# Graph network, one-hots chunk by chunk and weights in pieces: one change to a tuned kernel

## The chip, the cores and the metric

One core of one Trainium2 chip (eight cores, of which the others are idle) runs the whole program. The time is the device time of one execution in microseconds, from the first to the last instruction of the program with what lies around them; the median of three runs is compared.

## The reference

Four graph layers over 1250 nodes of 512 features and 21250 edges sorted by destination (self loops included), each after a layer norm and a relu, each added to x:

```python
deg = max(segment_sum(ones, dst), 1)
h = relu(layernorm(x)); x = x + L0(h)   # mean over neighbours: h @ W_self.T + (S0 h / deg) @ W_neigh.T + b, layer norm
h = relu(layernorm(x)); x = x + L1(h)   # two graph convolutions with edge_weight, normed by degrees
h = relu(layernorm(x)); x = x + L2(h)   # m = relu([h[src], edge_attr] @ W1.T + b1) @ W2.T + b2, summed at dst,
                                        # then a gated unit (W_ih, W_hh), batch norm, + h
h = relu(layernorm(x)); x = x + L3(h)   # segment_sum(h[src] * edge_weight1, dst) @ W.T + b
```

L0, L1 and L3 use the edges only through three matrices over (source, destination): the counts, the sums of edge_weight and the sums of edge_weight1. L2 needs every edge by itself.

## The kernel before, in words

The nodes are 10 tiles of 128 rows. The program goes through these stages:

- **Sort** (to about 260 us): edges are ordered by the pair (source tile, destination tile), 100 cells, and by the destination tile. GpSimd scatters a small row for each edge into cell_rows (L657).
- **Build** (about 297 to 541 us): the three matrices are built from 272 chunks of 128 edges, CELL_CHUNKS, in 34 turns of TURN = 8 chunks. For each chunk ACT makes a one-hot of the sources (L833, L838, two chunks at a time). VectorE makes a one-hot of the destinations (`hots`, L1546, two chunks in one tensor_tensor with is_equal, iota against the destinations spread over the columns). GpSimd multiplies it by the two edge weights (`weights_turn`, L711, two chunks in one tensor_tensor of 128x512). PE multiplies the source one-hot by the three destination matrices in one matmul of 384 columns (`build_blocks`, L1128) into one of four PSUM banks, and VectorE adds the block to the cell of the three matrices (`add_block`, L1562) at a place that it loads into registers, eight places a turn (`table_values`, L1551). The one-hots of the destinations have eight slots: four in the arena, four in tiles. VectorE's order in a turn is: addition of chunk 2q, one-hots of a pair three pairs ahead, addition of chunk 2q+1. An addition also waits for the addition before it (semaphore block_added), since two may go to one cell.
- Beside the build GpSimd scatters edge features in columns of 128 edges into dst_rows (`scatter_column`, L703), one column in each turn after the second weighting, in rounds of COL = 8 columns whose indices it prepares twice a round (L690, L691). EARLY = 34 // 8 = 4 rounds lie beside the build. The other 17 rounds of 21 follow (`scatter_edges`), beside the layers L0 and L1. SP loads the features for each half round (`edge_turn`, L510) and, in the middle of the stores of p_rows (L578), waits for all scatters (L575) before it fetches the first rows of the edge stage (L569).
- **Layers L0 and L1** (to about 805 us), then the node part of L2's message, p2, which SP stores to p_rows (to about 838 us).
- **Edge stage** of L2 (about 839 to 1162 us): 184 chunks of 128 edges by destination tile, in turns of WIDE = 16, 11 turns and a half. SP fetches the edge rows by fours (`rows_turn`, L569), GpSimd gathers the rows of p2 for the sources (L770, its indices copied by fours, L757), PE turns the edge features (L1237), multiplies them by W1e (L1244) and sums messages over destinations with a one-hot from ACT (L1258 to L1261), ACT and VectorE split the relu into a high and a low part (L937, L1677) after VectorE's addition (`message`, L1670), and VectorE adds the sum of two chunks to its destination tile (`add_sums`, L1684). The place of each sum is in a table; VectorE loads the eight places of a turn into registers at its start (L1551).
- In the first six turns SP also issues a 1 MB load of one of the six weight blocks of the gated unit, wt_dram to gru_w (L584), behind the four fetches of a turn.
- **Gated unit and L3** (to the end): PE is busy nearly all the time. It waits for gru_loaded at L1284.

Each engine works its own list in order; semaphores tie them. `at_least` (L68) is a wait that is left out for values not above zero.

## Time and profile before

| | |
|---|---|
| median of 3 runs | 1502.49 us |
| lowest, highest | 1500.05, 1512.97 us |
| profiled execution | 1504.09 us |
| its span, first to last instruction | 1501.9 us |
| mean granted TensorE clock | 0.953 of full speed |
| busy: PE, VectorE, ACT, GpSimd | 1310.6, 985.9, 564.5, 720.6 us |

The profile is of one execution; its own time is 1.6 us above the median. Engines: PE is TensorE's matmul, PEld its weight load, DVE VectorE, ACT ScalarE, POOL GpSimd, SP SyncE. A name with q (DVEq, SPq) is the sequencer of that engine. L12 is line 12 of the kernel. Busy times overlap, so they don't add up to the span.

### The profile page before, as it was taken

How to read it: one execution, taken by the hardware profiler on the slowest of the kernel's cores; microseconds unless marked ns; L12 is line 12 of the kernel's file. 1: busy time of each engine (PE TensorE's matmuls, PEld its weight loads, DVE VectorE, ACT ScalarE, POOL GpSimd, SP SyncE). 2: the span in 40 equal slices, each digit the busy share in tenths (PEclk: the TensorE clock that was granted, in tenths of full speed). 3: DMA queues.
4: the chain of work that ended last, by engine and by line, in shares of the span. 5: the costliest groups of instructions: out<-in, count | busy, mean ns of one | idle time of the engine just before them, and what ended most of it. 6: DMA issues, size and time to landing. Idle time of an engine off the chain costs nothing.

```text
span 1501.9 us, 19546 instructions
## 1 busy us (share of the span) xinstructions
PE 1310.6 (87%) x4184; PEld 688.5 (46%) x4184; DVE 985.9 (66%) x1719; ACT 564.5 (38%) x1438; POOL 720.6 (48%) x873
## 2 busy tenths in 40 slices
PE   5859897098888898959998898999997999997998
PEld 2534443033333333448774444444443444443775
DVE  8887253088888898832384587888886566667432
ACT  0202310166666610121011477878886222222210
POOL 0677777677777726766761466666664000000000
PEclk9989999599999998979999999999999999999999
DMA  8932522200000053343224577666666000000220
GB/s 338 333 98 72 182 71 73 76 28 16 23 18 16 9 227 119 121 151 96 87 77 159 169 226 231 219 221 194 209 206 161 33 1 0 0 0 18 70 88 34
DMA packets 81189, 167.87 MB, mean 112 GB/s; under 512 B 15436, under 2 KB 37838, under 8 KB 77812
## 3 DMA queue, kind: packets, MB, share of 16 engines
q1 hardware_dynamic: 52996, 102.19, 19.9%
q0 software_dynamic: 25472, 59.97, 13.3%
q10 hardware_dynamic: 2672, 5.11, 1.1%
q8 instruction: 24, 0.39, 0.1%
q14 instruction: 25, 0.20, 0.0%
HBM read 115.97 MB, written 51.25 MB: 111 GB/s over the span
## 4 chain that ended last, share of the span: by engine, by line
PE 49%; issue 15%; POOL 12%; DMA 11%; DVE 11%; POOLq 1%; DVEq 1%; ACT 1%; ACTq 0%
PE pb L1046 20%; DMA arena<-p_rows,gidx 8%; POOL cell_rows L657 7%; PE pb L1128 6%; PE pb L1154 6%; PE pb L1314 5%; PE pb L1244 4%; DMA cell_rows<-tiles,gidx 3%; PE pb L1162 2%; POOL tiles L711 2%; PE pb L1032 2%; POOL arena L711 1%; DVE arena L1366 1%; PE pb L1258 1%; PE pb L1260 1%
## 5 line engine op out<-in xcount | busy, mean ns | idle before, releaser
L703 POOL DMA_INDIRECT dst_rows<-ering,gidx x168 | 173.9, 1035 | 100.4 <-issue 71.9
L770 POOL DMA_INDIRECT arena<-p_rows,gidx x184 | 190.8, 1037 | 63.6 <-issue 54.4
L657 POOL DMA_INDIRECT cell_rows<-tiles,gidx x168 | 168.9, 1005 | 68.0 <-issue 39.6
L1244 PE MATMUL pb<-arena 128*128 128x512 f32 x368 | 191.6, 604 | 3.5 <-ACT arena L930 3.5
L1562 DVE TENSOR_TENSOR arena<-pb,arena 128x384 f32 x272 | 150.1, 552 | 46.3 <-PE pb L1128 25.1
L1670 DVE TENSOR_TENSOR arena<-pb,arena 128x512 f32<-128x512 f32 x184 | 123.5, 685 | 53.5 <-DMA arena<-p_rows,gidx 41.3
L1046 PE MATMUL pb<-ws,tiles 128*128 128x512 f32 (+1 forms) x360 | 146.1, 553 | 11.7 <-ACT tiles L792 11.7
L1128 PE MATMUL pb<-arena 128*128 128x384 f32 x272 | 107.4, 520 | 50.1 <-POOL arena L711 47.8
L833 ACT ACTIVATE arena<-iota,free 128x128 f32<-128x128 f32 x272 | 94.2, 393 | 125.9 <-PE pb L1128 83.3
L1128 PE MATMUL pb<-tiles,arena 128*128 128x384 f32 x272 | 106.1, 513 | 23.4 <-POOL tiles L711 21.0
L1260 PE MATMUL pb<-high,low 128*128 128x512 f32 x138 | 97.7, 708 | 20.8 <-DVE low L1677 11.1
L1046 PE MATMUL pb<-arena,tiles 128*128 128x512 f32 x240 | 104.1, 593 | 0.0
L1046 PE MATMUL pb<-arena 128*128 128x512 f32 x240 | 103.8, 592 | 0.0
L1677 DVE SCALAR_TENSOR_TENSOR low<-arena,high 128x512 fp32r<-128x512 f32 x138 | 94.5, 685 | 7.8 <-ACT high L937 5.7
L937 ACT ACTIVATE high<-arena 128x512 fp32r<-128x512 f32 x138 | 85.7, 621 | 33.9 <-DVE arena L1670 32.0
L1046 PEld LDWEIGHTS pb<-ws,tiles 128*128 128x128 f32 x360 | 66.6, 193 | 68.7 <-issue 53.6
L1128 PEld LDWEIGHTS pb<-arena 128*128 128x128 f32 x272 | 42.4, 192 | 114.6 <-ACT arena L838 88.7
L1154 PE MATMUL pb<-arena 128*128 128x256 f32 x400 | 88.2, 380 | 2.0 <-DVE arena L1635 1.4
L711 POOL TENSOR_TENSOR arena<-arena,free 128x512 f32<-128x512 f32 x68 | 71.0, 1044 | 36.2 <-DVE arena L1546 32.8
L1154 PEld LDWEIGHTS pb<-arena 128*128 128x128 f32 x400 | 75.8, 190 | 16.0 <-issue 3.3
L1314 PE MATMUL pb<-parts 128*128 128x512 f32 x300 | 75.2, 409 | 8.3 <-DVE parts L1726 8.2
L1162 PE MATMUL pb<-ws,arena 128*128 128x512 f32 x160 | 73.8, 617 | 9.4 <-DVE tiles L1606 7.0
(258 smaller groups left out, 2134.7 us busy)
## 6 DMA issues: line engine op xcount, KB each, us to landing
dst_rows<-arena SPq DMA_DIRECT2D x6, 2046.0 KB, 17.5
ering<-in_edge_attr_dram SPq DMA_DIRECT2D x41, 256.0 KB, 3.0
arena<-adj SPq DMA_DIRECT2D x10, 640.0 KB, 4.0
arena<-dst_rows SPq DMA_DIRECT2D x24, 264.0 KB, 3.1
ws<-dst_rows SPq DMA_DIRECT2D x22, 264.0 KB, 2.9
arena<-in_x_dram SPq DMA_DIRECT2D x18, 256.0 KB, 9.4
arena<-in_L_gnn_W_hh_dram SPq DMA_DIRECT2D x3, 1024.0 KB, 8.6
wt_hh<-ws SPq DMA_DIRECT2D x3, 1024.0 KB, 8.0
```

The lines of the kernel that those rows point to most:

```text
L657: nc.gpsimd.indirect_dma_start(cell_rows[:, :], bass.IndirectOffsetOnAxis(gidx[:, SPAN * a + k:SPAN * a + k + 1], 0), cring[:, a, k], None ...
L703: nc.gpsimd.indirect_dma_start(dst_rows[:, :], bass.IndirectOffsetOnAxis(gidx[:, k:k + 1], 0), ering[:, k, :], None).then_inc(e_scattered[ ...
L711: nc.gpsimd.tensor_tensor(hot[:, :, 1:3], hot[:, :, 0:1].to_broadcast([P, 2, 2, P]), cellm[:, bass.ds(TURN * i + 2 * q, 2), 2:4].unsqueeze ...
L770: nc.gpsimd.indirect_dma_start(rows[:, k, :], None, p_rows[:, :], bass.IndirectOffsetOnAxis(gidx[:, k:k + 1], 0)).then_inc(g_landed[k], 16)
L1046: ins = nc.tensor.matmul(b[:, 0:wide], x[:, k], w[:, k], start=m == 0, stop=m == n - 1)
L1128: nc.tensor.matmul(pb[k % 4][:, 0:3 * P], ohs[:, k], ohd(k, 1).rearrange("p a m d -> p (a m d)"), start=True, stop=True).then_inc(block_do ...
L1154: ins = nc.tensor.matmul(b[:, 0:wide], blocks_of[:, s], rows_of[:, s, 0:wide], start=s == 0, stop=s == NT - 1)
L1244: nc.tensor.matmul(e_bank(k)[:], erowT[:, k % 4], w1e_sb, start=True, stop=True).then_inc(edge_mm, 1)
L1260: nc.tensor.matmul(sums, hot, high[:, k % 4], start=k % 2 == 0, stop=False)
L1314: ins = nc.tensor.matmul(b[:], a3[:, t % 2, left, k], h3[:, right, k], start=k == 0 and left + right == 0, stop=k == NT - 1 and left == 1)
L1562: vtt(cell, pb[k % 4][:, 0:3 * P].rearrange("p (m d) -> p m d", m=3), cell, ALU.add).then_inc(block_added, 1)
L1670: vtt(row, e_bank(k)[:], row, ALU.add).then_inc(msg_added, 1)
```

## The change

- Build, VectorE: `hots` goes, `hot` comes: a one-hot of one chunk by a tensor_scalar with the chunk's destinations as per-partition scalars, after every addition, for the chunk eight further on, in the slot whose chunk has just been added. It has no wait of its own. Before the first turn eight such one-hots are made, for three of two chunks before.
- Build, GpSimd: one weighting for four chunks (128x1024) in the place of two of two chunks each; two a turn. PE waits for it once in four chunks.
- Edge columns beside the build: one in every second turn, after the second weighting. EARLY = 34 // 16 = 2 rounds, so 19 rounds of 21 follow the build.
- Weights of the gated unit: the six blocks lie side by side in one DRAM tensor and are loaded in 48 pieces of 256 columns (128x256, 1 KB a partition), four before turn 1, then one behind each fetch of four chunks' rows in turns 1 to 10, and four at the end.
- Edge stage, VectorE: the place of each sum is loaded by itself in `add_sums`, ahead of the wait for the sum: 92 loads of one place, for 12 loads of up to eight places at the start of each turn.

```diff
--- before.py
+++ after.py
@@ -58,11 +58,14 @@
 EW = DE + 4
 LN_EPS = 1e-5
 BN_EPS = 1e-5
+GRU_PIECES = 48
+GRU_PIECE = 6 * KT * D // GRU_PIECES
 GROUP = 8
 WIDE = 2 * GROUP
 WHOLE = 3
 TURN = 8
-EARLY = CELL_CHUNKS // TURN // COL
+HALF = TURN // 2
+EARLY = CELL_CHUNKS // TURN // (2 * COL)
 
 
 def at_least(eng, semaphore, value):
@@ -84,7 +87,11 @@
 
     stored_blocks = ["w1h", "hh0", "hh1", "hh2", "w3"]
     wt_names = stored_blocks + ["m0", "m1", "m2"]
-    wt_dram = {n: nc.dram_tensor("wt_" + n, (P, KT * D), F32, kind="Internal").ap() for n in wt_names}
+    gru_names = ["m0", "m1", "m2", "hh0", "hh1", "hh2"]
+    gru_dram = nc.dram_tensor("wt_gru", (P, len(gru_names) * KT * D), F32, kind="Internal").ap()
+    wt_dram = {n: nc.dram_tensor("wt_" + n, (P, KT * D), F32, kind="Internal").ap() for n in wt_names if n not in gru_names}
+    for n, name in enumerate(gru_names):
+        wt_dram[name] = gru_dram[:, n * KT * D:(n + 1) * KT * D]
     c_dram = [nc.dram_tensor(f"c{k}", (P, D), F32, kind="Internal").ap() for k in range(3)]
     z_dram = nc.dram_tensor("z", (P, NT * D), F32, kind="Internal").ap()
     ys_dram = nc.dram_tensor("ys", (P, NT * D), F32, kind="Internal").ap()
@@ -557,7 +564,7 @@
             sp.dma_start(vec[:, 1], b_hh[D:2 * D].rearrange("(a f) -> a f", a=1).to_broadcast([P, D])).then_inc(vec2_loaded, 16)
             edge_t = dst_rows.rearrange("(p c) w -> p c w", p=P)
 
-            def rows_turn(i, n=WIDE):
+            def rows_turn(i, n=WIDE, between=None):
                 for q in range(n // 4):
 
                     at_least(sp, turned, WIDE * i + 4 * q - 12)
@@ -567,6 +574,8 @@
                     at_least(sp, hot_ready, WIDE * i + 4 * q - 12)
                     sp.sem_inc(rows_passed, 1)
                     sp.dma_start(edge_rows(4 * q, 4), edge_t[:, bass.ds(WIDE * i + 4 * q, 4), :]).then_inc(erow_landed[q], 16)
+                    if between:
+                        between(q)
 
 
             for t in range(NT):
@@ -577,14 +586,20 @@
                 sp.wait_ge(dve_read, V[("p2", t)] + 1)
                 sp.dma_start(p_rows[t * P:(t + 1) * P, :], tiles[:, 2 + t % 2]).then_inc(p_stored[t % 2], 16)
 
-            gru_names = ["m0", "m1", "m2", "hh0", "hh1", "hh2"]
-            for i, name in enumerate(gru_names):
-                if i:
-                    rows_turn(i)
-                sp.dma_start(gru_w[:, i].rearrange("p k f -> p (k f)"), wt_dram[name]).then_inc(gru_loaded, 16)
-            with sp.Fori(len(gru_names), DST_CHUNKS // WIDE) as i:
-                rows_turn(i)
-            rows_turn(DST_CHUNKS // WIDE, DST_CHUNKS % WIDE)
+            gru_flat = gru_w.rearrange("p b k f -> p (b k f)")
+
+            def gru_piece(n):
+                c = bass.ds(GRU_PIECE * n, GRU_PIECE)
+                sp.dma_start(gru_flat[:, c], gru_dram[:, c]).then_inc(gru_loaded, 16)
+
+            for n in range(4):
+                gru_piece(n)
+            whole = DST_CHUNKS // WIDE
+            with sp.Fori(1, whole) as i:
+                rows_turn(i, WIDE, lambda q: gru_piece(4 * i + q))
+            rows_turn(whole, DST_CHUNKS % WIDE)
+            for n in range(4 * whole, GRU_PIECES):
+                gru_piece(n)
 
             sp.wait_ge(vec_folded, 1)
             sp.dma_start(vec[:, 0], mean2.rearrange("(a f) -> a f", a=1).to_broadcast([P, D])).then_inc(vec2_loaded, 16)
@@ -704,15 +719,15 @@
                                              ering[:, k, :], None).then_inc(e_scattered[k], 16)
 
             def weights_turn(i, with_column=None):
-                for q in range(TURN // 2):
-                    pool.wait_ge(dst_hot, TURN // 2 * i + q + 1)
+                for q in range(2):
+                    pool.wait_ge(dst_hot, TURN * i + HALF * (q + 1))
                     passed()
-                    hot = ohd(2 * q, 2)
-                    nc.gpsimd.tensor_tensor(hot[:, :, 1:3], hot[:, :, 0:1].to_broadcast([P, 2, 2, P]),
-                                            cellm[:, bass.ds(TURN * i + 2 * q, 2), 2:4].unsqueeze(3).to_broadcast([P, 2, 2, P]),
+                    hot = ohd(HALF * q, HALF)
+                    nc.gpsimd.tensor_tensor(hot[:, :, 1:3], hot[:, :, 0:1].to_broadcast([P, HALF, 2, P]),
+                                            cellm[:, bass.ds(TURN * i + HALF * q, HALF), 2:4].unsqueeze(3).to_broadcast([P, HALF, 2, P]),
                                             ALU.mult).then_inc(weighted, 1)
-                    if q == 1 and with_column is not None:
-                        scatter_column(with_column)
+                if with_column is not None:
+                    scatter_column(with_column)
 
             def weights_and_edges(i):
 
@@ -720,13 +735,14 @@
                     if k % 4 == 0:
                         prepare_edges(i, k // 4)
                         edges_there(i, k // 4)
-                    weights_turn(COL * i + k, k)
+                    weights_turn(2 * COL * i + 2 * k, k)
+                    weights_turn(2 * COL * i + 2 * k + 1)
 
             pool.wait_ge(cells_loaded, 16)
             weights_and_edges(0)
             with pool.Fori(1, EARLY) as i:
                 weights_and_edges(i)
-            for i in range(COL * EARLY, CELL_CHUNKS // TURN):
+            for i in range(2 * COL * EARLY, CELL_CHUNKS // TURN):
                 weights_turn(i)
 
             def scatter_edges(i, q, last=False):
@@ -1124,7 +1140,8 @@
                         at_least(pe, block_added, TURN * i + k - 3)
                         if k % 2 == 0:
                             pe.wait_ge(src_hot, TURN // 2 * i + k // 2 + 1)
-                            pe.wait_ge(weighted, TURN // 2 * i + k // 2 + 1)
+                        if k % HALF == 0:
+                            pe.wait_ge(weighted, 2 * i + k // HALF + 1)
                         nc.tensor.matmul(pb[k % 4][:, 0:3 * P], ohs[:, k], ohd(k, 1).rearrange("p a m d -> p (a m d)"),
                                          start=True, stop=True).then_inc(block_done, 1)
 
@@ -1281,7 +1298,7 @@
             turn(turns, DST_CHUNKS % WIDE, False, True)
             s_edges(turns, DST_CHUNKS % WIDE - 1)
 
-            pe.wait_ge(gru_loaded, 16 * 6)
+            pe.wait_ge(gru_loaded, 16 * GRU_PIECES)
             pe.wait_ge(sums_added, DST_PAIRS)
             def blocks4(tile):
                 return tile.rearrange("p (k n) -> p k n", k=KT)
@@ -1540,11 +1557,10 @@
                 dve.wait_ge(ye_stored[k], 16 * (NT // 2))
             link(nc.vector.memset(adj[:, 0:6 * D], 0.0))
 
-            def hots(i, q):
-
-                at_least(dve, block_done, TURN * i + 2 * q - 6)
-                vtt(ohd(2 * q, 2)[:, :, 0], iota1[:].unsqueeze(1).to_broadcast([P, 2, P]),
-                    cellm[:, bass.ds(TURN * i + 2 * q, 2), 1:2].to_broadcast([P, 2, P]), ALU.is_equal).then_inc(dst_hot, 1)
+            def hot(i, k):
+
+                vts(ohd(k, 1)[:, 0, 0], iota1[:], cellm[:, bass.ds(TURN * i + k, 1), 1:2].rearrange("p a w -> p (a w)"), None,
+                    ALU.is_equal).then_inc(dst_hot, 1)
 
             def table_values(table, last):
 
@@ -1563,17 +1579,16 @@
 
             def turn(i, last):
                 at = table_values(cell_at[0:1, bass.ds(TURN * i, TURN)], (CELLS - 1) * P)
-                for q in range(TURN // 2):
-                    add_block(i, 2 * q, at[2 * q])
-                    if not last or q < TURN // 2 - 3:
-                        hots(i + (q + 3) // 4, (q + 3) % 4)
-                    add_block(i, 2 * q + 1, at[2 * q + 1])
+                for k in range(TURN):
+                    add_block(i, k, at[k])
+                    if not last:
+                        hot(i + 1, k)
 
             dve.wait_ge(cells_loaded, 16)
             dve.wait_ge(wt_stored[0], 32)
             turns = CELL_CHUNKS // TURN
-            for q in range(3):
-                hots(0, q)
+            for k in range(TURN):
+                hot(0, k)
             turn(0, False)
             with dve.Fori(1, turns - 1) as i:
                 turn(i, False)
@@ -1676,8 +1691,9 @@
                 dve.wait_ge(high_ready, WIDE * i + k + 1)
                 vstt(low_part[:, k % 4], rows[:, k % GROUP], 0.0, high[:, k % 4].bitcast(F32), ALU.max, ALU.subtract).then_inc(msg_ready, 1)
 
-            def add_sums(i, q, at):
+            def add_sums(i, q):
                 n = WIDE // 2 * i + q
+                at = table_values(dst_at[0:1, bass.ds(n, 1)], (NT - 1) * D)[0]
                 dve.wait_ge(summed, 2 * n + 2)
                 at_least(dve, sums_added, n)
                 tile = g[:, bass.ds(at, D)]
@@ -1685,19 +1701,15 @@
 
             def turn(i, n, first, last):
                 pairs = WIDE // 2
-                if first:
-                    at = [None] + list(table_values(dst_at[0:1, 0:n // 2 - 1], (NT - 1) * D))
-                else:
-                    at = table_values(dst_at[0:1, bass.ds(pairs * i - 1, n // 2 + last)], (NT - 1) * D)
                 for k in range(n):
                     if not last or k + 2 < n:
                         message(i + (k + 2) // WIDE, (k + 2) % WIDE)
                     if not last or k + 1 < n:
                         low(i + (k + 1) // WIDE, (k + 1) % WIDE)
                     if k % 2 == 1 and not (first and k == 1):
-                        add_sums(i if k > 1 else i - 1, (k // 2 - 1) % pairs, at[k // 2])
+                        add_sums(i if k > 1 else i - 1, (k // 2 - 1) % pairs)
                 if last:
-                    add_sums(i, n // 2 - 1, at[n // 2])
+                    add_sums(i, n // 2 - 1)
 
             turns = DST_CHUNKS // WIDE
             message(0, 0)
```

## Rows read from the trace of the kernel before

**Rows 1.** The page, costliest groups: line, engine, op, out<-in, busy and mean ns, idle, releaser.

```profile
L1562 DVE TENSOR_TENSOR arena<-pb,arena 128x384 f32 x272 | 150.1, 552 | 46.3 <-PE pb L1128 25.1
...
L1128 PE MATMUL pb<-arena 128*128 128x384 f32 x272 | 107.4, 520 | 50.1 <-POOL arena L711 47.8
```

**Rows 2.** Timeline of the build, one turn: start us, us, engine line, idle before it.

```profile
414.03 1.06 POOL L711 TENSOR_TENSOR tiles<-tiles,free 128x512 f32<-128x512 f32 x1
...
414.67 0.71 DVE L1546 TENSOR_TENSOR tiles<-iota,free 128x256 f32<-128x256 f32 x1
...
415.30 0.54 DVE L1562 TENSOR_TENSOR arena<-pb,arena 128x384 f32 x1
...
416.05 0.56 DVE L1562 TENSOR_TENSOR arena<-pb,arena 128x384 f32 x1 [0.20 <-DVE arena L1562]
416.52 0.46 DVE L1546 TENSOR_TENSOR arena<-iota,free 128x256 f32<-128x256 f32 x1
...
417.25 1.04 POOL L711 TENSOR_TENSOR arena<-arena,free 128x512 f32<-128x512 f32 x1 [0.55 <-DVE arena L1546]
```

**Rows 3.** Chain that ended last, build and edge stage: start us, us, piece.

```profile
415.23 1.58 PE pb L1128 x4
421.08 1.07 POOL tiles L711
...
1065.10 1.84 DVEq L1551
1091.16 1.85 DVEq L1551
```

**Rows 4.** Windows of the build and of 17 us of the edge stage, busy us by engine.

```profile
300.00:541.00 241.00, 210.51 (x541) 82.22 (x539) 197.72 (x404) 146.53 (x396) 175.16 (x181) 0.99 0.06 18
1048.00:1065.00 17.00, 17.00 (x57) 9.03 (x56) 15.36 (x26) 15.11 (x45) 11.27 (x14) 1.00 0.70 207
```

**Rows 5.** The quarter copies of POOL and the edge additions by their lines.

```profile
1048.78 0.19 POOL L757 COPY gidx<-ws 128x4 int32<-128x4 int32 x1 [1.18 <-PE pb L1261]
...
1054.94 0.19 POOL L757 COPY gidx<-arena 128x4 int32<-128x4 int32 x1 [0.44 <-DMA arena<-p_rows,gidx]
...
L1670 DVE TENSOR_TENSOR arena<-pb,arena x184: 672/682/693, 844.8 to 1156.9; 128x512 f32<-128x512 f32 x184
```

**Rows 6.** Timeline of DVE around one turn of the edge stage.

```profile
1062.91 1.28 DVE L1670 TENSOR_TENSOR arena<-pb,arena 128x512 f32<-128x512 f32 x2
...
1064.90 0.68 DVE L1684 TENSOR_TENSOR arena<-pb,arena 128x512 f32 x1
1067.19 0.69 DVE L1670 TENSOR_TENSOR arena<-pb,arena 128x512 f32<-128x512 f32 x1 [1.61 <-PE pb L1244]
```

**Rows 7.** DMA issues: count, KB each, us to landing.

```profile
arena<-wt_hh SPq DMA_DIRECT2D x3, 1024.0 KB, 6.3
```

**Rows 8.** Timeline of the sort: comparisons with a per-partition scalar beside POOL scatters.

```profile
97.93 0.97 POOL L657 DMA_INDIRECT cell_rows<-tiles,gidx  x1 [0.30 <-issue]
...
98.44 0.48 DVE L1418 TENSOR_SCALAR arena<-arena 128x100 f32<-128x100 f32 x1
...
99.25 0.28 DVE L1418 TENSOR_SCALAR arena<-arena 128x100 f32<-128x100 f32 x1
```

**Rows 9.** Timeline of the build's first turn: a weighting on POOL and a one-hot beside it.

```profile
299.45 1.06 POOL L711 TENSOR_TENSOR tiles<-tiles,free 128x512 f32<-128x512 f32 x1
...
299.61 1.19 DVE L1546 TENSOR_TENSOR tiles<-iota,free 128x256 f32<-128x256 f32 x1
```

**Rows 10.** Register loads on DVE, by their line: duration ns min/median/max.

```profile
L1551 DVEq TENSOR_LOAD <-places_at x46: 595/598/1867, 295.1 to 1146.1; - x46
```

**Rows 11.** Scatters of edge columns after the build, and what SP does behind them.

```profile
L703 POOL DMA_INDIRECT dst_rows<-ering,gidx x136: 964/971/6193, 568.4 to 784.3; - x136
...
786.84 0.35 SPq L548 DMA_DIRECT2D arena<-in_L_gnn_b_dram  x1
...
819.83 0.90 SPq L569 DMA_DIRECT2D arena<-dst_rows  x2
```

## The prediction

> **What bounds the kernel now.** I read the costliest groups of the page first, then the chain of waits for the two stages that the change touches (the build and the edge stage of the third layer), then each stage's timeline, and last single lines of code.
>
> In the build the groups show three engines that are nearly full at once [rows 1]: 272 additions on VectorE of 552 ns and, between them, the matmuls of L1128, of which those that read the arena half wait 47.8 us for GpSimd's weighting. The chain shows how the turn of 8 chunks is held up [rows 2, 3]: the weighting L711 of 1.06 us at 414.03, then PE at 415.23, and the same weighting again at 421.08, which is 7.05 us later. It started at 414.03 because the scatter of an edge column stood ahead of it on GpSimd. PE itself needs 1.58 us for two chunks [rows 3], 0.79 each, 6.3 us a turn, and VectorE is busy for 197.7 of 241 us [rows 4]. So a turn of 7.1 us (241 us for the 34 turns) has 0.8 us that better order could win, 26 us in all, and no more: PE is the floor.
>
> In the edge stage PE is busy in all of 17 us between two turn ends [rows 4], and four chunks take 6.16 us (from one quarter copy to the next that I show) [rows 5]. But a turn of four such quarters takes 26.06 us, from one register load to the next [rows 3]: 1.4 us more than 4 x 6.16. VectorE shows what it is: it stands from 1065.58 to 1067.19, 1.61 us, put down to PE by the wait, but the chain has the register load of 1.84 us there [rows 3, 6]. All additions span 312 us for 11.5 turns, 27.1 each [rows 5], so 1.1 us a turn more is lost in other turns; six of them issue a 1 MB weight load that lands after 6.3 us, in competition with the gathers [rows 7].
>
> **The build: what is added on VectorE.** Four one-hots of two chunks a turn (tensor_tensor, two SBUF inputs, 0.46 us where nothing disturbs [rows 2]) become eight of one chunk as tensor_scalar with a per-partition scalar. No row shows 128 elements of it; the same form of 100 elements takes 0.28 us [rows 8], so I take 0.29 (bounds 0.28 and 0.46, the double width). As an addition that follows an addition waits 0.20 us for it [rows 2], and an instruction starts 0.08 us before the end of the one ahead, a one-hot of 0.29 fits nearly into the gap: from addition to addition 0.77 us. Alone that would be 6.2 us a turn, just under PE's 6.3. The semaphore wait that each one-hot loses is one that the addition ahead of it has already made; it is worth nothing.
>
> **The build: what is moved on GpSimd, and its price.** This decides. A one-hot that meets a weighting on GpSimd doesn't run beside it. At 414.67 it began 0.42 us before the weighting's end and took 0.71 us; at 299.61 it began 0.90 us before the end and took 1.19 [rows 2, 9]. In both it ended 0.29 us after GpSimd let go. So the weighting holds something the one-hot needs for the whole of the instruction. The old order hides this: only one of the four one-hots of a turn meets a weighting for long, since the one-hot is what releases the weighting. Is the new form held as well? The three comparisons of 100 elements give the nearest rows: one began 0.46 us before the end of a GpSimd scatter and took 0.48, ending 0.02 us after it, while another one that began as a scatter did took 0.28 [rows 8]. So this form too is held by GpSimd, at least in the late part of a scatter. A weighting against this form is in no row; bounds are no hold and a full hold, and I take the full one, which the one-hots of the same stage show.
>
> Now four chunks in the new order, from the end of the last of their one-hots. The weighting starts 0.27 us later (416.98 to 417.25 [rows 2]). It does four chunks: at most 2 x 1.04 = 2.09 us, at least 1.90 if the 0.19 us of a copy of four words [rows 5] is the fixed part; I take 2.06. It ends at 2.33. VectorE meanwhile does one addition, whose one-hot starts at about 0.40, after the weighting, and is held to 2.33 and 0.12 more (between the 0.02 and the 0.29 above) = 2.45. The next addition starts 0.08 earlier, at 2.37, and three steps of 0.77 follow: 4.7 us for four chunks, 9.4 for a turn, against 7.1. PE needs 3.2 of the 4.7 and waits; the register load of 0.6 us at the turn's start [rows 10] lies inside the held time, at no cost; the scatter, now one in two turns, stands behind both weightings and in GpSimd's idle time. 33 turns carry one-hots (the last has none): 33 x 2.3 = 76, less 1 for the last = **+75 us**. Low end (1.90 and 0.02): 4.4 per four, +56. High end (2.09, 0.29, and 0.4 us of a scatter's hold in one group of four): about 5.0, +92.
>
> The Trainium skill has a rule that speaks against this change: its page "SBUF — State Buffer", section "SBUF: two separate sides", says that VectorE and GpSimd share one port pair as an exclusive lock, held for the whole instruction, wanted by a VectorE instruction with two SBUF inputs or in a mode that reads through both ports. Its page "VectorE: DVE Perf Modes" (What auto-detection actually checks) puts a one-source instruction from SBUF to SBUF in such a mode, which the new one-hot would be. By that rule the sum stands as above; without it the stage would be the rival below. The trace agrees for the old form, to 0.01 us.
>
> **Edge columns.** The loop beside the build now has 2 rounds of 8 columns for 4, so 16 more columns are scattered after it. 136 took from 568.4 to 785.3 (with the last 0.97), 1.6 us each [rows 11]: +25.5 us, to 810.8. SP passes the wait for all scatters only at 819.83, when it fetches the first rows [rows 11]; with 2.5 us of landing some 6 us are left, so nothing there. SP's bias loads at 786.84 [rows 11] stand behind the edge loads and move by some 14 us, to just where VectorE's first sums of that layer need them: +1 us (0 to 5).
>
> **Weights of the unit in pieces.** 48 pieces of 128 KB for 6 of 1 MB, four each 16 chunks, behind each fetch of edge rows. SP issues them (48 for 6 issues of under 0.5 us each) and is idle otherwise; the row fetches behind a piece have three quarters of a turn in hand. The 6.3 us of a burst [rows 7] become 0.8 us at a time, under what the gathers have in hand. Of the 1.1 us x 11.5 = 13 us that are lost outside the loads I take half, **-7 us** (bounds 0 and -13; the end of the stage still has the 1 MB load of w3).
>
> **Register loads of the edge stage.** One load of eight places a turn goes, and with it 1.4 us: 11 turns, **-15 us**. It is replaced by 92 loads of one place ahead of each sum. One place is in no row. The 46 loads take between 0.595 (the median too, those of the build) and 1.867 us [rows 10], all of eight or nearly so; one place can't well cost more than 0.6 us, perhaps 0.3. VectorE's sequencer runs an instruction ahead: the 1.84 us load began at 1065.10, in the middle of the 0.68 us sum. A quarter is 9 instructions that start 0.60 apart (two take 1.28 [rows 6]), 5.4 us of 6.16, so two loads a quarter have 0.76 us of room: hidden, 0. If each stood bare at 0.6, a quarter would take 6.6, +0.44 x 46 = +20. The page "DMA: Bandwidth & Descriptors" of the Trainium skill (Latency and other measured facts) has a floor of some 600 ns for such a load, which is that high end.
>
> **Sum**, against the profiled execution of 1504.1 us: +75 +1 -7 -15 = +54, 1558.1. The median of the runs is 1.6 us lower: **1556.5 us**.
>
> **Rivals.** (a) *The new one-hot isn't held.* If a one-source instruction passes a weighting, the turn is 8 x 0.77 plus some 0.5 us for the register load, 6.7 us: 33 x -0.4 = -13, and the rest is as above, -21: 1502.5 - 34 = 1468 us, faster. It decides where the hold adds less than 0.2 us a chunk. For it: the comparison at 99.25 took 0.28 beside a scatter [rows 8]. Against it: the one at 98.44. Chance 0.09. (b) *Half a hold*, as by a scatter: some 0.15 us on half the one-hots, a turn of 7.7, +20, which the edge stage gives back: 1502 us. Chance 0.05. (c) *The loads stand bare* while the hold is there: +20 on the forecast, 1577. Chance 0.05. (d) *TensorE's clock falls* in the build, now that it is busy two thirds of the time in pieces of 3.2 us. The build has 0.99 with 87% busy [rows 4]; at the lower level (1.2 GHz) four chunks would take 6.3 us, 12.6 a turn, far over 1600. In gaps of only 1.5 us I don't expect it: 0.02. The forecast itself has 0.79.
>
> **How the numbers follow.** The likeliest case's own range is 1534 to 1580 (build +56 to +92 with the ends improbable together, edge stage -28 to 0), and holds it 9 times in 10, 0.71. With most of (c) and all of (b) that makes 0.8, so the range is 1498 to 1582. A measurement of this kernel tells about 1% from no change. Faster by more: (a) and a little of luck, 0.10. Within 1% (1487 to 1517): (b), 0.06. Slower: 0.84.
>
> **What would show it.** In the changed profile: weightings of 2.0 to 2.1 us x68; of every four one-hots one of over 1.5 us, ending 0.0 to 0.3 us after a weighting, and three of 0.29; turns of 9.4 us; in the edge stage turns of 24.6 to 25 with no idle of 1.6 us, register loads under 0.6 us. I am wrong if the one-hots keep one duration beside the weightings, or if a quarter of the edge stage comes out longer than 6.16 us.

## The result, and the profile after

The changed kernel takes 1540.3 us (median of four runs, 1538.9 to 1544.4), the kernel before 1505.1 beside it: ratio 1.024 (1.020 to 1.028), 35.2 us slower. I had said slower, at 1556.5, with +54 us. So the direction and the mechanism of the build came out. Two terms of the sum were far too large, one of each sign, so that they partly cancelled.

First, where in the program the time went. These are the additions of the build in both kernels and, of the changed kernel, VectorE's additions of the edge stage (`message`) and one half of the one-hots (line, engine, operation, count: duration ns min/median/max, first and last start). The message additions of before are in [rows 5]. Before:

```profile
L1562 DVE TENSOR_TENSOR arena<-pb,arena x272: 542/556/559, 299.1 to 540.5; 128x384 f32 x136
```

After:

```profile
L1578 DVE TENSOR_TENSOR arena<-pb,arena x272: 542/558/559, 300.1 to 591.5; 128x384 f32 x136
...
L1685 DVE TENSOR_TENSOR arena<-pb,arena x184: 677/690/694, 894.5 to 1193.8; 128x512 f32<-128x512 f32 x184
...
L1562 DVE TENSOR_SCALAR tiles<-iota,free x136: 270/278/1941, 295.9 to 585.5; 128x128 f32<-128x128 f32 x136
```

The last addition of the build starts at 591.5 and not 540.5: **+51.0 us**. From there to the first message addition it is 303.0 us for 304.3: **-1.3**. The message additions span 299.3 us for 312.1: **-12.8**. What is left of the span (1537.1, before 1501.9) is 343.3 for 345.0: -1.7. Together +35.2, in the profiled executions as in the medians. The parts are of one execution each. Between the last addition of the build and the first message addition the fourteen traces of this case have between 302.5 and 310.2 us, so a difference of some microseconds in that stretch says nothing.

The timeline of the build shows the mechanism (start us, us, engine line, idle before it and what ended it), one half turn after the other:

```profile
412.36 1.90 POOL L726 TENSOR_TENSOR tiles<-tiles,free 128x1024 f32<-128x1024 f32 x1 [2.44 <-DVE tiles L1562]
...
413.34 1.00 DVE L1562 TENSOR_SCALAR arena<-iota,free 128x128 f32<-128x128 f32 x1
...
414.26 0.55 DVE L1578 TENSOR_TENSOR arena<-pb,arena 128x384 f32 x1
...
414.31 2.98 PE L1145 MATMUL pb<-tiles,arena 128*128 128x384 f32 x8 [1.36 <-POOL tiles L726]
414.73 0.27 DVE L1562 TENSOR_SCALAR arena<-iota,free 128x128 f32<-128x128 f32 x1
...
415.01 0.56 DVE L1578 TENSOR_TENSOR arena<-pb,arena 128x384 f32 x1
...
415.77 0.56 DVE L1578 TENSOR_TENSOR arena<-pb,arena 128x384 f32 x1
...
416.53 0.56 DVE L1578 TENSOR_TENSOR arena<-pb,arena 128x384 f32 x1
416.70 1.90 POOL L726 TENSOR_TENSOR arena<-arena,free 128x1024 f32<-128x1024 f32 x1 [2.44 <-DVE arena L1562]
...
417.00 1.68 DVE L1562 TENSOR_SCALAR tiles<-iota,free 128x128 f32<-128x128 f32 x1
...
418.60 0.54 DVE L1578 TENSOR_TENSOR arena<-pb,arena 128x384 f32 x1
```

A one-hot that nothing disturbs takes 0.27 us. The two that begin while the weighting L726 runs take 1.00 and 1.68, whatever is left of it: they end at 414.34 and 418.68, 0.08 us after the weighting's end (414.26, 418.60), and the additions follow. In the whole build 66 of the 272 one-hots begin while a weighting runs; every one of them is longer than 0.9 us and ends 0.08 or 0.09 us after the weighting. From weighting to weighting it is 4.34 us, so a turn of eight chunks is 8.68, for 7.05 before [rows 3]. GpSimd waits 2.44 us of each 4.34 for VectorE and PE waits 1.36 for GpSimd: the three engines now take turns. The page of the profile counts the same waits for the whole stage. The window of the build (its length, then busy us of PE, PEld, DVE, ACT, POOL; granted clock, DMA share, GB/s) has PE busy for 201.7 of 291 us, where it was 210.5 of 241 [rows 4]:

```profile
L1578 DVE TENSOR_TENSOR arena<-pb,arena 128x384 f32 x272 | 150.9, 555 | 26.6 <-PE pb L1145 24.2
...
L726 POOL TENSOR_TENSOR tiles<-tiles,free 128x1024 f32<-128x1024 f32 x34 | 64.6, 1901 | 81.0 <-DVE tiles L1562 81.0
...
L1562 DVE TENSOR_SCALAR tiles<-iota,free 128x128 f32<-128x128 f32 x136 | 85.4, 630 | 0.0
```

```profile
300.00:591.00 291.00, 201.71 (x542) 86.54 (x541) 266.15 (x535) 146.52 (x396) 143.09 (x91) 1.00 0.02 7
```

The mean of 630 ns is the trap of this view: by its source line, above, the same one-hot has a median of 278 and a maximum of 1941. One in four is long and makes the mean. The granted clock is 1.00 (full, 2.4 GHz), so PE's 1.36 us gaps cost no clock.

### The profile page after: what moved, and what is told of

Read it like the earlier page. It is cut to its first block, busy times and chain, and to the rows that moved or that the text cites. A ratio compares the mean times of both kernels' runs of the same rounds, so it can differ in the third digit from the quotient of the medians.

```text
span 1537.1 us, 19708 instructions
## 1 busy us (share of the span) xinstructions
PE 1297.5 (84%) x4184; PEld 689.9 (45%) x4184; DVE 1060.0 (69%) x1855; ACT 564.9 (37%) x1438; POOL 703.9 (46%) x805
## 3 DMA queue, kind: packets, MB, share of 16 engines
q0 software_dynamic: 25472, 59.97, 12.8%
## 4 chain that ended last, share of the span: by engine, by line
PE 44%; issue 18%; DVE 13%; POOL 10%; DMA 9%; DVEq 3%; ACT 1%; POOLq 1%; ACTq 0%; SPq 0%
PE pb L1062 20%; POOL cell_rows L672 8%; DMA arena<-p_rows,gidx 7%; PE pb L1171 6%; PE pb L1331 5%; PE pb L1261 4%; DVE arena L1578 4%; PE pb L1179 2%; DMA cell_rows<-tiles,gidx 2%; PE pb L1048 1%; PE pb L1277 1%; DVE tiles L1562 1%; PE pb L1275 1%; PE pb L1085 1%; DVE arena L1562 1%
## 5 line engine op out<-in xcount | busy, mean ns | idle before, releaser
L718 POOL DMA_INDIRECT dst_rows<-ering,gidx x168 | 166.0, 988 | 106.0 <-issue 71.9
L1145 PE MATMUL pb<-arena 128*128 128x384 f32 x272 | 102.7, 521 | 88.8 <-ACT arena L854 44.6
L1685 DVE TENSOR_TENSOR arena<-pb,arena 128x512 f32<-128x512 f32 x184 | 124.1, 686 | 39.8 <-DMA arena<-p_rows,gidx 35.2
L1145 PE MATMUL pb<-tiles,arena 128*128 128x384 f32 x272 | 100.9, 514 | 44.9 <-POOL tiles L726 44.9
L1145 PEld LDWEIGHTS pb<-arena 128*128 128x128 f32 x272 | 44.1, 191 | 147.6 <-POOL arena L726 64.4
L726 POOL TENSOR_TENSOR tiles<-tiles,free 128x1024 f32<-128x1024 f32 x34 | 64.6, 1901 | 81.0 <-DVE tiles L1562 81.0
L1277 PE MATMUL pb<-high,low 128*128 128x512 f32 x138 | 93.4, 677 | 9.3 <-DVE arena L1700 7.1
L726 POOL TENSOR_TENSOR arena<-arena,free 128x1024 f32<-128x1024 f32 x34 | 64.5, 1896 | 62.7 <-DVE arena L1562 62.1
L1145 PEld LDWEIGHTS pb<-tiles,arena 128*128 128x128 f32 x272 | 43.6, 188 | 102.0 <-POOL tiles L726 65.2
L1562 DVE TENSOR_SCALAR tiles<-iota,free 128x128 f32<-128x128 f32 x136 | 85.4, 630 | 0.0
```

Source lines behind the costliest of these rows:

```text
L718: nc.gpsimd.indirect_dma_start(dst_rows[:, :], bass.IndirectOffsetOnAxis(gidx[:, k:k + 1], 0), ering[:, k, :], None).then_inc(e_scattered[ ...
L726: nc.gpsimd.tensor_tensor(hot[:, :, 1:3], hot[:, :, 0:1].to_broadcast([P, HALF, 2, P]), cellm[:, bass.ds(TURN * i + HALF * q, HALF), 2:4]. ...
L1145: nc.tensor.matmul(pb[k % 4][:, 0:3 * P], ohs[:, k], ohd(k, 1).rearrange("p a m d -> p (a m d)"), start=True, stop=True).then_inc(block_do ...
L1277: nc.tensor.matmul(sums, hot, high[:, k % 4], start=k % 2 == 0, stop=False)
L1562: vts(ohd(k, 1)[:, 0, 0], iota1[:], cellm[:, bass.ds(TURN * i + k, 1), 1:2].rearrange("p a w -> p (a w)"), None, ALU.is_equal).then_inc(ds ...
L1685: vtt(row, e_bank(k)[:], row, ALU.add).then_inc(msg_added, 1)
```

## The experiments

**One: which part costs, which part gives?** Three kernels take only edge-stage parts of the change into the kernel before; the build is the old one. First pieces and single loads together, then each alone.

```diff
 # kernel before, VectorE in the edge stage (e1, e2)
-  at = table_values(dst_at[0:1, bass.ds(pairs * i - 1, n // 2 + last)], ...)   # eight places, in turn
+  at = table_values(dst_at[0:1, bass.ds(n, 1)], ...)[0]                        # one, ahead of each sum
 # kernel before, on SP (e1, e3)
-  for i, name in enumerate(gru_names): ... sp.dma_start(gru_w[:, i], wt_dram[name])   # 1 MB
+  rows_turn(i, WIDE, lambda q: gru_piece(4 * i + q))                                  # 128 KB
```

> The kernel before with the two parts of the edge stage alone: weights of the unit in pieces, and one register load a sum. If the build carries the whole loss, this is 13 us faster than before (ratio 0.991, 1492 us), the 324.8 us from the last store of p_rows to the unit's first transpose fall to 312, as in the changed kernel. If part of the loss comes from the edge stage's parts through the order of the queues, it is not faster.

> The kernel before with one register load a sum in the place of one of eight a turn, alone. Theory of the prediction: the gap of 1.6 us a turn on VectorE goes and the loads of 0.3 us are hidden, -15 us (ratio 0.990). Rival: the gap goes but each load stands partly bare ahead of the wait for the sum, so a quarter of the edge stage grows from 6.16 to 6.35 us, the 0.2 x 46 = 9 us being given back, -6 us (ratio 0.996).

> The kernel before with the weights of the unit in pieces alone. Theory of the prediction: turns with a 1 MB load lose less, -7 us (0.995). Rival one: the gathers were late anyway and the pieces only spread the same bytes, 0 (1.000). Rival two: pieces in the later turns disturb what ran clean before, so a clean turn grows from 26.0 to 26.5 us and the sum is 0 or above.

Measured: both together 1489.6 us, ratio to before 0.990 (0.987 to 0.993), -14.0 us, the turn of the build still 7.05. The changed kernel less this one is 50.7 us: the whole loss and more is the build's. Loads alone 1503.3, ratio 1.000 (0.998 to 1.002): no gain that the runs show. Pieces alone 1497.0, 0.995 (0.993 to 0.998): -6.5 us, as predicted, and the turns without a 1 MB load stay at 25.9 to 26.2 us. Why do the loads give so little alone? The groups of the message additions say part of it (busy, mean ns, idle before them and what ended it). Before:

```profile
L1670 DVE TENSOR_TENSOR arena<-pb,arena 128x512 f32<-128x512 f32 x184 | 123.5, 685 | 53.5 <-DMA arena<-p_rows,gidx 41.3 <-PE pb L1244 11.0
```

With single loads alone:

```profile
L1670 DVE TENSOR_TENSOR arena<-pb,arena 128x512 f32<-128x512 f32 x184 | 124.8, 686 | 49.7 <-DMA arena<-p_rows,gidx 46.1 <-PE pb L1244 0.9
```

The idle time that stood against PE, which was really the load of eight places [rows 3, 6], falls from 11.0 to 0.9 us. But the wait for gathered rows grows from 41.3 to 46.1. In the turns that carry a 1 MB weight load the additions are late by the gathers whether the register load is there or not: those turns stay at 27.4 to 29.1 us, while the quiet ones fall from 26.0 to between 25.0 and 25.5.

By the medians the loads give 0.2 us alone and 7.5 on top of the pieces. The traces don't show that difference. These are the message additions with single loads alone, with pieces alone, and with both:

```profile
L1670 DVE TENSOR_TENSOR arena<-pb,arena x184: 673/690/693, 849.9 to 1156.4; 128x512 f32<-128x512 f32 x184
```

```profile
L1684 DVE TENSOR_TENSOR arena<-pb,arena x184: 670/681/693, 847.4 to 1152.1; 128x512 f32<-128x512 f32 x184
```

```profile
L1684 DVE TENSOR_TENSOR arena<-pb,arena x184: 671/684/693, 846.6 to 1144.9; 128x512 f32<-128x512 f32 x184
```

They span 306.5, 304.7 and 298.3 us, for 312.1 before: the single loads shorten the stage by 5.6 us alone and by 6.4 on top of the pieces. In the first of these traces the stretch ahead of the stage, whose code is the old one, took 310.2 us for 304.3, so that the span of the execution is shorter by 2.3 us only. So the loads are worth some 0 to 6 us alone, and whether they need the pieces to count isn't shown.

**Two: is it the hold?** My theory: the one-hot is held because it and the weighting both work on SBUF. The rival: the order itself (four chunks released at once) costs the time. In the first kernel the one-hots read their constant row from PSUM instead of SBUF, all else as in the changed kernel; in the second the same is done to the kernel before.

```diff
+ link(nc.vector.tensor_copy(pb[7][:, 0:P], iota1[:]))      # once, ahead of the build
- vts(ohd(k, 1)[:, 0, 0], iota1[:], ...)                    # changed kernel
+ vts(ohd(k, 1)[:, 0, 0], pb[7][:, 0:P], ...)
- vtt(ohd(2 * q, 2)[:, :, 0], iota1[:].unsqueeze(1)...)     # kernel before
+ vtt(ohd(2 * q, 2)[:, :, 0], pb[7][:, 0:P].unsqueeze(1)...)
```

> The changed kernel, but the one-hots of the destinations read the row of numbers 1 to 128 from a PSUM bank that is free during the build, in the place of SBUF; everything else as in the change. Theory (a weighting on GpSimd holds a port that the one-hot wants because its source lies in SBUF): all 272 one-hots take one duration, under 0.35 us, the turn of the build falls from 8.68 to 6.4 to 6.9 us, -60 to -75 us against the change, 1465 to 1480 us, so faster than before by 2%. Rival (the turn is long because four chunks wait for one weighting of 1.90 us, whatever VectorE does meanwhile): the turn stays at 8.5 or above, 1535 to 1545 us.

> The kernel before, but its one-hots of two chunks read the row of numbers from a free PSUM bank in the place of SBUF, so that one input is left in SBUF. Theory of the port: its four one-hots a turn, of which one or two were held 0.25 us or more, all take one duration of about 0.4 us, and the turn falls from 7.05 to 6.6 to 6.9 us, -5 to -15 us against before, 1489 to 1499 us. Rival (the port cost nothing in the order of the kernel before, since GpSimd's scatter sets the turn): 7.05 a turn, 1503 us.

Measured: the changed kernel with the row in PSUM takes 1478.6 us, ratio to before 0.983 (0.980 to 0.986), 62 us less than with the row in SBUF, from one operand. Its one-hots by their source line, and its timeline:

```profile
L1562 DVE TENSOR_SCALAR arena<-pb,free x136: 340/342/351, 294.8 to 519.2; 128x128 f32<-128x128 f32 x136
```

```profile
411.86 1.89 POOL L726 TENSOR_TENSOR arena<-arena,free 128x1024 f32<-128x1024 f32 x1 [0.63 <-DVE arena L1562]
...
412.37 0.56 DVE L1578 TENSOR_TENSOR arena<-pb,arena 128x384 f32 x1
...
412.84 0.34 DVE L1562 TENSOR_SCALAR tiles<-pb,free 128x128 f32<-128x128 f32 x1
413.12 0.56 DVE L1578 TENSOR_TENSOR arena<-pb,arena 128x384 f32 x1
413.60 0.34 DVE L1562 TENSOR_SCALAR tiles<-pb,free 128x128 f32<-128x128 f32 x1
...
415.31 0.56 DVE L1578 TENSOR_TENSOR arena<-pb,arena 128x384 f32 x1 [0.62 <-PE pb L1145]
```

None of 272 is held: 340 to 351 ns, though 165 of them begin while a weighting runs; in the changed kernel the maximum was 1941. They still write to SBUF and read their per-partition scalars there, so it is neither of these that is held. Undisturbed, reading PSUM is the dearer form (342 ns for 278), and the stage is still 63 us shorter, with a turn of 6.74 us. The hold is the cause. Without it the order of four at once costs next to nothing (6.70 us a turn in the old order, below), and it wins nothing either. The gap of 0.62 before 415.31 is the register load of eight places (it begins at 414.44, takes 0.59, and the addition starts 0.28 us after its end), though the view names PE.

The kernel before with the row in PSUM takes 1492.1 us, ratio 0.991 (0.989 to 0.994), -12.4 us. All its one-hots fall to one duration, and the turn from 7.05 to 6.70:

```profile
L1546 DVE TENSOR_TENSOR arena<-pb,free x68: 411/414/424, 295.1 to 517.9; 128x256 f32<-128x256 f32 x68
```

So the old order lost about 0.35 us a turn to the hold, the new one 1.94. And the build part of the change has no gain of its own once nothing is held: this kernel (0.991) and the one with both edge parts (0.990) would make 0.982 together, and the changed kernel with its row in PSUM, which has the new order as well, measured 0.983. The Trainium skill's page "SBUF — State Buffer", section "SBUF: two separate sides", has the port pair of VectorE and GpSimd as an exclusive lock for the whole instruction; these two pairs of kernels agree, for the form with two SBUF inputs and for the one-source form.

**Three: is a shorter weighting enough?** The changed kernel with weightings of two chunks, four a turn, the one-hots reading SBUF again; PE waits for one in two chunks.

```diff
- for q in range(2):  pool.wait_ge(dst_hot, TURN * i + HALF * (q + 1)) ...   # four chunks
+ for q in range(4):  pool.wait_ge(dst_hot, TURN * i + 2 * (q + 1)) ...      # two chunks
```

> The changed kernel with weightings of two chunks, four a turn, in the place of four chunks, two a turn; the one-hots chunk by chunk from SBUF stay. Theory (each weighting holds one one-hot until it ends, and the whole cycle of VectorE is addition, held one-hot, then free ones): per two chunks 0.16 + 1.04 + 0.76 = 1.96 us, from the 4.34 = 0.16 + 1.90 + 3 x 0.76 of four chunks, so 7.85 us a turn, -27 us against the change, 1513 us. Rival (what costs is that four chunks wait for one long weighting): the turn falls to that of the kernel before, 7.1 us, 1488 us.

Measured: 1519.4 us, ratio 1.010 (1.007 to 1.013), 6 us above the 1513 expected; median turn 8.07. Here one one-hot of every two is held:

```profile
410.42 0.27 DVE L1562 TENSOR_SCALAR tiles<-iota,free 128x128 f32<-128x128 f32 x1
...
410.69 0.56 DVE L1578 TENSOR_TENSOR arena<-pb,arena 128x384 f32 x1
...
410.87 1.04 POOL L726 TENSOR_TENSOR tiles<-tiles,free 128x512 f32<-128x512 f32 x1 [0.92 <-DVE tiles L1562]
...
411.17 0.82 DVE L1562 TENSOR_SCALAR tiles<-iota,free 128x128 f32<-128x128 f32 x1
...
412.83 1.04 POOL L726 TENSOR_TENSOR tiles<-tiles,free 128x512 f32<-128x512 f32 x1 [0.92 <-DVE tiles L1562]
412.89 0.56 DVE L1578 TENSOR_TENSOR arena<-pb,arena 128x384 f32 x1 [0.23 <-issue]
...
414.03 1.01 POOL L718 DMA_INDIRECT dst_rows<-ering,gidx  x1 [0.15 <-issue]
...
415.06 1.05 POOL L726 TENSOR_TENSOR arena<-arena,free 128x512 f32<-128x512 f32 x1
```

At 411.17 it is held to the weighting's end (411.91) and 0.08 more. The loop over two chunks is 0.18 from a one-hot's end to the weighting, 1.04 for it, and 0.74 for the next addition and its one-hot: 1.96, four times a turn 7.85. Over four chunks it was 0.18, 1.90 and 2.26: 4.34, twice a turn 8.68. So a shorter weighting shortens the loop but doesn't open it, and that the one-hot is of one chunk doesn't protect it. Turn by turn the trace has 7.85 us in every second turn, as worked out, and 8.15 in the others. Those are the turns with an edge column: its scatter begins at 414.03, behind the turn's first weighting, and the next weighting has to wait for its end (415.06), 2.23 us after the one before it instead of 1.96. In the changed kernel, where GpSimd stands for 2.44 us after each weighting, the scatter costs nothing. The gap of 0.23 before 412.89, behind the register load, is in the turns of 7.85 as well and lies under the weighting that runs meanwhile.

**Four: what limits the clean quarters of the edge stage?** I had PE as the floor, 6.16 us; but with the load of eight gone the median quarter (four chunks) is 6.35 us in the kernel with both edge parts and 6.38 in the changed one. The timeline of GpSimd in the kernel with both edge parts shows another loop:

```profile
1071.13 0.18 POOL L771 COPY gidx<-arena 128x4 int32<-128x4 int32 x1 [0.48 <-DMA arena<-p_rows,gidx]
...
1073.44 0.96 POOL L784 DMA_INDIRECT arena<-p_rows,gidx  x1 [0.30 <-issue]
...
1077.49 0.18 POOL L771 COPY gidx<-arena 128x4 int32<-128x4 int32 x1 [0.52 <-DMA arena<-p_rows,gidx]
```

The next four indices are copied into a ring of eight slots only when the gather that reads the slot has landed. From copy to copy it is 6.36 us. The landings in the trace confirm the wait: 42 of 43 such copies begin 0.32 to 0.34 us after the last of their four gathers has landed. With sixteen slots the copy waits for the gathers 16 chunks back, and no longer for those 8 back:

```diff
- gidx = sb("gidx", [P, 2 * SPAN], I32)
+ gidx = sb("gidx", [P, WIDE], I32)
- at_least(pool, g_landed[k % GROUP], 16 * (2 * i + k // GROUP))
+ at_least(pool, g_landed[k % GROUP], 16 * (2 * i + k // GROUP - 1))
```

> The changed kernel with 16 slots for the indices of the gathers in the place of 8, so that GpSimd's copy of four indices waits for the landing of the gathers 16 chunks back and not 8. Theory (the edge stage runs in a loop of gather, 4.0 us to its landing, index copy, 0.7 us, third and fourth gather, 1.6 us: 6.36 us for four chunks, which is what the clean turns show): a quarter falls to 5.7 to 6.0 us, -15 to -28 us against the change, 1512 to 1525 us. Rival, the reading of the prediction (PE is the floor at 6.16 us a quarter): 6.16 to 6.3 us, 0 to -5 us.

Measured: 1526.2 us, 14 less than the changed kernel (ratio to before 1.013, 1.009 to 1.017); clean turns 24.3 to 25.0, quarters of 6.12 (median). The landings that the copies wait for now lie 11 us or more back. The view still names a gather as what ended the idle time ahead of most copies, but it can't be that any more:

```profile
1050.14 0.56 POOL L773 COPY gidx<-ws 128x4 int32<-128x4 int32 x1 [0.60 <-DMA arena<-p_rows,gidx]
...
1056.30 0.54 POOL L773 COPY gidx<-ws 128x4 int32<-128x4 int32 x1 [0.63 <-DMA arena<-p_rows,gidx]
```

The loop was the bound. The quarter didn't fall as far as the expectation had it, to 5.7 to 6.0 us: 6.12 is near the 6.16 that I had read as PE's, and it stayed in every kernel below with sixteen slots. Two engines fill such a quarter. PE is busy for all of the 24.0 us from 1050 to 1074. GpSimd's list fills the 6.16 us from copy to copy as well: the copy, now 0.56 us for 0.18, four gathers of 0.95 to 1.00 with 0.16 to 0.30 ahead of each, and 0.6 ahead of the next copy. In the whole stage its gathers stand against PE only five times, for 7.8 us together. No run separates the two, and none shows why the copy became longer.

**Five: what does a register load cost?** The table of places is moved by one word in the kernel before, so that the loads of eight begin at a multiple of eight words.

```diff
- places_at = sb("places_at", [1, CELL_CHUNKS + DST_PAIRS], I32);      dst_at = places_at[:, CELL_CHUNKS:]
+ places_at = sb("places_at", [1, CELL_CHUNKS + 8 + DST_PAIRS], I32);  dst_at = places_at[:, CELL_CHUNKS + 1:...]
```

> The kernel before with the table of the sums' places moved by one word, so that the load of eight places at a turn's start begins at a multiple of eight words, like those of the build. Theory (the words' start sets the price: eight words from an odd place 1.84 us, from a multiple of eight 0.6): the edge stage's loads of eight take 0.6 us and VectorE's gap at a clean turn falls from 1.6 to below 0.5 us. Rival (the load is long since it meets a sum in flight and a busy engine): it stays at 1.8 us.

Measured, in a single run: 1506.6 us beside 1504.5, and by the source line

```profile
L1551 DVEq TENSOR_LOAD <-places_at x46: 594/598/1641, 295.2 to 1148.6; - x46
```

against 595/598/1867 in [rows 10]. The 1.84 us loads of the edge stage are now 0.6; the one of 1.64 that remains has seven words from an odd place. What made them dear was the start address, not the stage. VectorE's gap at the end of a clean turn falls from 1.61 us to at most 0.43, as expected, and three clean turns in a row take 24.9 to 25.3 us. The run as a whole shows no gain: turns with 1 MB loads took up to 31 us, and one run can't tell a few microseconds.

**Six: do the parts add up, and which is best?** All on the changed kernel with the row in PSUM and sixteen slots: first these two alone, then with weightings of two chunks, then also with the edge stage's loads in batches of eight (aligned) again, and last with the build's places loaded one at a time between addition and one-hot.

```diff
 # the last of the four, in the build
-  at = table_values(cell_at[0:1, bass.ds(TURN * i, TURN)], ...)        # eight, once a turn
+  at = place(k + 1)                                                    # one, after each addition
```

> The changed kernel with the row of numbers in PSUM and 16 index slots for the gathers. The two lie in stages that don't touch, so both gains should stand: 1478.6 - 14 = 1465 us (1460 to 1470), build turn 6.74, clean edge turn 24.6 us. Rival (the shorter edge stage was partly won from the longer build by way of the scatters behind it): 1472 us or above.

> The same with weightings of two chunks, four a turn. Theory (without the hold the turn of 6.74 is a loop: last one-hot of a group, weighting of 1.90, matmuls, additions; a weighting of 1.04 shortens it until PE's 6.3 us bound): 6.3 to 6.45 a turn, -10 to -14 us, 1452 to 1456 us. Rival (more instructions on GpSimd, 4 x 1.04 against 2 x 1.90 and their waits, with the scatter ahead of one of them, make it the bound, as in the kernel before): 6.7 or above, no gain.

> The kernel of two-chunk weightings, 16 index slots and PSUM once more, with the register loads of the edge stage again eight at a turn's start, from a table moved by one word so that they start at a multiple of eight. 8 x 0.3 us of loads, hidden or partly so, become one of 0.6 us that stands bare for some 0.3. If the single loads were hidden, this is 0 to +3 us; if each stood bare in part (VectorE is near PE's floor with them), -3 to -6 us.

> The kernel of the run before (row of numbers in PSUM, weightings of two chunks, 16 index slots, aligned table in the edge stage), with the build's register load of eight places at a turn's start replaced by loads of one place: the first at the turn's start, the others each between an addition and the one-hot behind it. Theory (with the hold gone the turn of 6.75 us is VectorE's 8 x 0.76 and 0.67 for the load of eight that stands between the last one-hot and the first addition): a load of 0.3 us fits under the 0.56 us addition that runs, 8 x 0.76 + 0.37 = 6.45 us a turn, -10 us, 1455 us. Rival (VectorE's sequencer has no room for 0.3 us between addition and one-hot): each one-hot starts 0.1 to 0.3 us late, the turn grows to 7.5 or more, +20 us.

Measured, ratio to before: 1466.7 us, 0.975 (0.970 to 0.979); 1465.9, 0.975 (0.971 to 0.980); 1464.9, 0.975 (0.971 to 0.980); 1479.4, 0.984 (0.982 to 0.986). The first is close to what the two parts sum to, the 1465 expected. The first three can't be told apart: without the hold the size of the weighting is worth nothing (turn 6.75 both), against my expectation that its loop set the turn, and single loads are as good as aligned batches (the message additions span 287.1 and 286.3 us), so neither shows. They are some 36 us faster than before, 74 faster than the change. All of them have the new order of the build. The old one with its row in PSUM, the pieces, the loads and sixteen slots was not run; the parts measured above put it at about 1464 us (1504.5 less 12.4, 14.0 and 14), which is no slower.

The last went the rival's way. The load of 0.30 us moves the one-hot by 0.10, and each step from addition to addition is 0.85 us for 0.76; the timeline of that kernel:

```profile
410.54 0.56 DVE L1577 TENSOR_TENSOR arena<-pb,arena 128x384 f32 x1
411.12 0.35 DVE L1561 TENSOR_SCALAR arena<-pb,free 128x128 f32<-128x128 f32 x1
411.39 0.56 DVE L1577 TENSOR_TENSOR arena<-pb,arena 128x384 f32 x1
...
416.16 0.56 DVE L1577 TENSOR_TENSOR arena<-pb,arena 128x384 f32 x1 [0.44 <-PE pb L1144]
```

The turn is 7.33 us, and the gap at its start is 0.44 where the batch left 0.62. So the turn of 6.74 is VectorE's: eight steps of 0.76 and 0.66 at the turn's start. 0.59 us in 33 turns is 19 us; 14.6 arrived. The build's additions end 18.6 us later and the first message addition begins 14.9 later; the 3.7 us between lie within what that stretch varies from trace to trace (302.5 to 310.2 us).

## Why the prediction was right, and where its terms were off

- **"So the weighting holds something the one-hot needs for the whole of the instruction", and "this form too is held"**: right. One of four is held (two in a turn of eight), to 0.08 us after the weighting's end; reading PSUM takes it away. Rival (a), the one-hot not held, has its own measurement: it gave a turn of 6.7 us, and the kernel whose one-hots aren't held has 6.74. The rival's turn was sound, its premise false; its 1468 us would have been 11 too low (1478.6 measured), most of it for the register loads below. The sign that I gave, one of four over 1.5 us, holds in every second group: of the 66 held ones 34 took over 1.5 us, and the others, behind a register load, about 1.0.
- **The build, "+75 us"**: measured +51. This is the largest error: four small terms of one sign in a half turn that runs 66 times. The weighting of four chunks took 1.90 us, the low bound, not 2.06: 0.18 us of each weighting is fixed (2 x 1.04 less 1.90), close to the 0.19 us of a small copy [rows 5], and I should have gone by it. It started 0.18 after the last one-hot (416.52 to 416.70), not 0.27. The next addition starts at the weighting's very end (418.60), not 0.04 behind it, and what follows took 2.26 for 2.31. That is 4.34 for 4.7, and 0.72 us a turn in 33 turns is 24 us: the whole error of the term. The register load lay inside the held time, as said: the one-hot behind it (413.34) is held for less by as much as the load delays it.
- **Edge columns, "+1"**: measured -1.3 for the stretch, within its variation of 302.5 to 310.2 us, so the runs neither show nor exclude +1. The last scatter starts at 858.6 and SP passes the wait for all of them at 871.09, so a margin was left, as worked out.
- **Pieces, "-7"**: -6.5 alone (between -3.5 and -10). Right.
- **Register loads, "-15"**: the step that failed. A load of one place is 0.30 us and hidden, as I said of it; the 0.6 us of the high end didn't come. But taking 1.4 us out of 11 turns gave, alone, 0.2 us in the medians and 5.6 in the trace, and on top of the pieces 7.5 and 6.4: half of the -15 at most. I had counted the gain in every turn; about half of the turns were late by their gathers whether the load was there or not, and in the others the ring of indices held the quarter at 6.36 us. "I am wrong if a quarter of the edge stage comes out longer than 6.16 us", I had written, and it did: 6.38 in the changed kernel. I read "PE busy in all of 17 us" as a floor of 6.16 us for four chunks, and passed over the copy at 1054.94 in that window, which waited for a landing [rows 5]: two loops, 3% apart.
- **The clock** (rival d): 1.00 in the build, no loss. **The loads stand bare** (rival c): fell, single and batch are equal (1465.9 and 1464.9).
- The last part of the sum, -22 for the edge stage, was -12.8. The two errors, -24 in the build and +9 there, with the -2 before the edge stage and the -1.7 behind it, make the 19 us between the +54 and the +35. That the +9 had the other sign was luck.

## What to carry to other kernels

Read from the trace not only how long a VectorE instruction takes but where it ends. Where it ends a fixed time behind a GpSimd instruction (here 0.08 us for one form and 0.29 for the other), it was held, and what is added to that GpSimd instruction can come back on VectorE. Here a constant operand kept in PSUM cost 0.06 us an instruction and saved 62 us of the run. Don't count the gain of a removed wait in every turn before you have asked which wait ends last when it is gone. And take a change apart before you drop or keep it: with one operand moved, the kernel that lost 35 us won 25, of which 14 are its edge parts and 12 the operand, and none its new order of the build.

## What the hardware showed that I had not expected

- The price of a register load hangs on where it begins: eight words from a multiple of eight 0.60 us (the first of a kernel 0.86), seven words from one 1.06, five from an odd place 1.20, seven from one 1.64, eight 1.84 to 1.87, one word 0.30. Places that are even but no multiple of eight are in no run.
- A weighting of twice the size isn't twice the time: 1.04 us for 128x512, 1.90 for 128x1024.
- A one-source comparison from SBUF is the faster one when alone (278 ns for 342 from PSUM) and the slower one by up to 1.6 us (1941 ns for 342) beside GpSimd.
- In two places the idle time that the views put down to PE was a register load (0.62 us in the build, 1.61 in the edge stage): a load isn't an instruction that releases anything, so the views name the semaphore behind it.
